# Eight-core displaced attention: the maxima of tile 0 made in the projection stage

### Which function is being tuned?

```python
def _lofi(x, Wl_q, Wl_kv, Wl_proj, bl_proj):          # 6 heads of 32, x is group-normalised
    q = (x.reshape(Bx, N, C) @ Wl_q)...               # N = 96*96 = 9216 queries
    xp = x.reshape(Bx, H // 2, 2, W // 2, 2, C).mean(axis=(2, 4))
    kv = (xp.reshape(Bx, M, C) @ Wl_kv)...            # M = 48*48 = 2304 keys
    attn = jnp.einsum('bhnd,bhmd->bhnm', q, k) * SCALE
    attn = jax.nn.softmax(attn, axis=-1)
    out = jnp.einsum('bhnm,bhmd->bhnd', attn, v)
    return out.transpose(0, 2, 1, 3).reshape(Bx, N, L_DIM) @ Wl_proj + bl_proj
# layer 0: x + concat(window attention, _lofi) of the group-normalised x
# layer 1: x + displaced depthwise 5x5 convolution of the group-normalised x
```

### What was edited?

Tile 0 has its maxima made in `low_projections`. Its q rows (chunk 0 of head 0) and, after every chunk, the k rows of head 0 are copied inside SBUF from the staging tiles into `q_ring` and `k_ring`, which are now allocated for both stages. Behind units 1 to 6 of chunk s + 1, PE makes two 384-key products of chunk s into a pair of PSUM banks (`max_unit0`), and VectorE reduces them together (`read_unit0`); the units of the last chunk and `split_max0` follow at the end. The two new double banks of PSUM come from the unit ring, which goes from eight banks to four. The low part of x moves from GpSimd to VectorE, the 2x2 sums move from VectorE to GpSimd. Global attention begins with moving the maxima of tile 0, loads q for tiles 1 to 3 and only v for head 0, and makes 10 units (of tile 1) before the first score. 1575 units are left for it; the places with ten units are now pairs 3, 12 and 21.

```diff
@@ -549,13 +549,16 @@
     MEAN = 1 / W_UP / WN
     BANK = 512
     QN = TOK // BANK
-    RING = 8
+    RING = 4
+    QB = TOK // LANES
+    MAX_FROM = 1
     units = [("q", mt, i) for mt in range(MT) for i in range(QN)] + [("k", mt, 0) for mt in range(MT)] + [("v", 0, i) for i in range(2)]
     UNITS = len(units)
     LOW_UNITS = [n for n, u in enumerate(units) if u[0] != "v"]
     NL = len(LOW_UNITS)
     K_AT = units.index(("k", 0, 0))
     AHEAD_AT = (2, 3, 5)
+    LOW_AT = (3, 4, 6)
     POOLED_AT = 1
     KV_LOADS = 2 * MT + WT
...
         v_st = sb("v_st", [LANES, WT, HD])
+        part0 = sb("part0", [LANES, QB, CHUNKS])
+        tile0 = sb("tile0", [LANES, 32])
+        rows0 = sb("rows0", [LANES, 32])
         ring_ps = ctx.enter_context(nc.psum_tensor("lring_ps", [LANES, RING, BANK], f32))
+        max0_ps = ctx.enter_context(nc.psum_tensor("max0_ps", [LANES, 2, 2, BANK], f32))
         x_loaded, xn_done, xh_done, xl_done = [sem(f"lx_loaded{i}") for i in range(2)], sem("lxn_done"), sem("lxh_done"), sem("lxl_done")
...
                     sp.wait_ge(dve_evac, left_low(UNITS * s + QN * (mt + 1) - 1))
+                    if s == 0 and mt == 0:
+                        for row, part in ((0, 0), (D, 0), (2 * D, 1)):
+                            sp.dma_start(q_ring[row:row + D, 0, :], q_st[0:D, 0, part, :]).then_inc(q0_in, 16)
...
                         sp.dma_start(dst, q_st[:, mt, part, :]).then_inc(q_saved, 16)
                 sp.wait_ge(dve_evac, NL * (s + 1))
+                for row, part in ((0, 0), (D, 1), (2 * D, 0)):
+                    sp.dma_start(k_ring[row:row + D, 0, s * WIN:(s + 1) * WIN], k_st[0:D, 0, part, :]).then_inc(k0_in, 16)
                 for mt in range(MT):
                     for part in range(2):
...
+            def max_unit0(s, j):
+                n = QB // 2 * s + j
+                if j == 0:
+                    pe.wait_ge(k0_in, 48 * (s + 1))
+                    pe.wait_ge(q0_in, 48)
+                if n >= 2:
+                    pe.wait_ge(max0_read, n - 1)
+                for i in range(2):
+                    last = nc.tensor.matmul(max0_ps[:, n % 2, i, 0:WIN], q_ring[0:3 * D, 0, (2 * j + i) * LANES:(2 * j + i + 1) * LANES],
+                                            k_ring[0:3 * D, 0, s * WIN:(s + 1) * WIN], start=True, stop=True)
+                last.then_inc(max0_filled, 1)
             with pe.If(roles["tensor"] == LOW):
                 for s in range(CHUNKS):
@@ -660,6 +687,10 @@
                             pe.wait_ge(ph_done, s + 1)
                             pe.wait_ge(pl_done, s + 1)
                         unit(s, n)
+                        if s > 0 and 0 <= n - MAX_FROM < QB // 2:
+                            max_unit0(s - 1, n - MAX_FROM)
+                for j in range(QB // 2):
+                    max_unit0(CHUNKS - 1, j)
...
                     act.wait_ge(q_saved, 16 * 2 * MT * s)
+                    act.wait_ge(q0_in, 48)
                 elif s > 0:
                     act.wait_ge(kv_saved, 16 * KV_LOADS * s)
+                    act.wait_ge(k0_in, 48 * s)
                 if kind == "q":
...
@@ -709,43 +742,43 @@
         @block.gpsimd
         def _(pool):
-            def low_part(s, ct):
-                pool.wait_ge(xh_done, CT * s + ct + 1)
-                nc.gpsimd.tensor_tensor(xl[:, s % 2, ct, :], xn[:, ct, :], xh[:, s % 2, ct, :], ALU.subtract).then_inc(xl_done, 1)
-            with pool.If(roles["gpsimd"] == LOW):
-                for s in range(CHUNKS):
-                    for ct in range(CT):
-                        low_part(s, ct)
-        @block.vector
-        def _(dve):
-            def normalise(s, ct):
-                if s >= 1:
-                    dve.wait_ge(x_loaded[s % 2], 16 * CT * ((s + 1) // 2))
-                if s >= 1:
-                    dve.wait_ge(xh_done, CT * (s - 1) + ct + 1)
-                    dve.wait_ge(xl_done, CT * (s - 1) + ct + 1)
-                    dve.wait_ge(summed, (WN - 1) * CT * s)
-                normalise_piece(nc, xn[:, ct, :], x_ring[:, s % 2, ct, :], mean_rstd, ct, IMW).then_inc(xn_done, 1)
             def window_sums(s, ct):
                 base = (WN - 1) * (CT * s + ct)
                 view = xn[:, ct, :].rearrange("p (i w) -> p i w", i=WN)
                 for i in range(1, WN):
                     if i == 1:
-                        dve.wait_ge(xn_done, CT * s + ct + 1)
+                        pool.wait_ge(xn_done, CT * s + ct + 1)
                         if s > 0:
-                            dve.wait_ge(pl_done, s)
+                            pool.wait_ge(pl_done, s)
                     else:
-                        dve.wait_ge(summed, base + i - 1)
+                        pool.wait_ge(summed, base + i - 1)
                     first = view[:, 0] if i == 1 else pool4[:, ct, :]
-                    nc.vector.tensor_tensor(pool4[:, ct, :], first, view[:, i], ALU.add).then_inc(summed, 1)
+                    nc.gpsimd.tensor_tensor(pool4[:, ct, :], first, view[:, i], ALU.add).then_inc(summed, 1)
+            with pool.If(roles["gpsimd"] == LOW):
+                for s in range(CHUNKS):
+                    for ct in range(CT):
+                        window_sums(s, ct)
+        @block.vector
+        def _(dve):
+            def normalise(s, ct):
+                if s >= 1:
+                    dve.wait_ge(x_loaded[s % 2], 16 * CT * ((s + 1) // 2))
+                if s >= 1:
+                    dve.wait_ge(xh_done, CT * (s - 1) + ct + 1)
+                    dve.wait_ge(xl_done, CT * (s - 1) + ct + 1)
+                    dve.wait_ge(summed, (WN - 1) * CT * s)
+                normalise_piece(nc, xn[:, ct, :], x_ring[:, s % 2, ct, :], mean_rstd, ct, IMW).then_inc(xn_done, 1)
+            def low_part(s, ct):
+                dve.wait_ge(xh_done, CT * s + ct + 1)
+                nc.vector.tensor_tensor(xl[:, s % 2, ct, :], xn[:, ct, :], xh[:, s % 2, ct, :], ALU.subtract).then_inc(xl_done, 1)
...
@@ -766,21 +799,48 @@
                                                          ALU.mult, ALU.subtract)
                 ins.then_inc(dve_evac, 1)
+            def read_unit0(s, j):
+                n = QB // 2 * s + j
+                dve.wait_ge(max0_filled, n + 1)
+                nc.vector.tensor_reduce(part0[:, 2 * j:2 * j + 2, s], max0_ps[:, n % 2, :, 0:WIN], AX.X, ALU.max).then_inc(max0_read, 1)
+            def split_max0():
+                dve.wait_ge(max0_read, QB // 2 * CHUNKS)
+                dve.wait_ge(split0, 1)
+                nc.vector.tensor_reduce(tile0[:, 0:QB], part0[:, :, :], AX.X, ALU.max).then_inc(split0, 1)
...
+                nc.vector.transpose(rows0[:, :], tile0[:, :]).then_inc(split0, 1)
...
+                nc.vector.tensor_scalar(max_split[:, 0, :], rows0[:, :], -1.0 / step_value, None, ALU.mult).then_inc(split0, 1)
...
+                nc.vector.scalar_tensor_tensor(max_split[:, 1, :], rows0[:, :], -1.0 / step_value, max_split[:, 0, :],
+                                               ALU.mult, ALU.subtract).then_inc(split0, 1)
+                dve.wait_ge(split0, 5)
             with dve.If(roles["vector"] == LOW):
+                nc.vector.memset(tile0[:, :], 0.0).then_inc(split0, 1)
                 for ct in range(CT):
                     normalise(0, ct)
+                for ct in range(CT):
+                    low_part(0, ct)
                 for s in range(CHUNKS):
-                    for ct in range(CT):
-                        window_sums(s, ct)
                     for n in LOW_UNITS:
                         if n in AHEAD_AT and s + 1 < CHUNKS:
                             normalise(s + 1, AHEAD_AT.index(n))
+                        rest(s, n)
+                        if n in LOW_AT and s + 1 < CHUNKS:
+                            low_part(s + 1, LOW_AT.index(n))
                         if n == POOLED_AT:
                             pooled_low(s)
-                        rest(s, n)
-def global_attention(nc, roles, q_dram, k_dram, v_dram, m_dram, att_dram, att_early):
+                        if s > 0 and 0 <= n - MAX_FROM < QB // 2:
+                            read_unit0(s - 1, n - MAX_FROM)
+                for j in range(QB // 2):
+                    read_unit0(CHUNKS - 1, j)
+                split_max0()
...
@@ -822,9 +882,9 @@
     WIDE_AT = 2
     QB_PATTERN = 4
     MAXU = QB // QB_PATTERN * PERIOD * len(PATTERN)
-    MAX_FIRST = MAXU + 2 * PERIOD
-    CATCH_UP = 3
-    MAX_AHEAD = MAX_FIRST + 3 * PERIOD
+    MAX_UNITS = MAXU * (TILES - 1)
+    MAX_FIRST = 2 * PERIOD
+    EXTRA_AT = (3, 12, 21)
     assert MAXU == PERIOD * PAIRS
     MAX_AT = {0: 1, 2: 2, 4: 1, 5: 1}
...
@@ -922,9 +979,8 @@
         def max_units(t, pair):
             n = PAIRS * t + pair
-            extra = [min(3, (m + 8) // 9) for m in (n, n + 1)]
-            first = MAX_FIRST + PERIOD * (n + extra[0])
-            return range(min(first, MAXU * TILES), min(first + PERIOD * (1 + extra[1] - extra[0]), MAXU * TILES))
```

(121 more changed lines are left out.)

### Where does the old version spend its time?

How to read it: one execution, slowest core, us unless ns; L and a number is a source line. 1 busy time by engine, 2 the same in 40 slices (tenths; PEclk the granted TensorE clock), 3 DMA queues, 4 the chain that set the end, 5 groups by cost and what they waited for, 6 DMA issues and landing times. The chain is left out here.

```text
span 1833.3 us, 28558 instructions; the slowest of 8 cores (580.2 to 1833.3 us)
## 1 busy us (share of the span) xinstructions
PE 1646.6 (90%) x10794; PEld 645.5 (35%) x10794; DVE 1485.2 (81%) x2195; ACT 1155.1 (63%) x2196; POOL 1386.6 (76%) x674
## 2 busy tenths in 40 slices
PE   0198869999999999999999999999999999998567
PEld 0155513333333333333333333333333333332147
DVE  7688588777898888998889988989989899881184
ACT  1244305556677777777777777777777777767552
POOL 3244203668899999998999999999899999889440
PEclk9977757778899999999999999999999999999878
DMA  9645315878899999999999999999999999999487
GB/s 286 223 143 168 84 36 104 164 147 169 177 194 191 206 200 201 201 194 201 202 198 201 200 203 202 200 200 197 205 195 201 201 199 197 202 200 198 100 241 155
DMA packets 110027, 338.42 MB, mean 185 GB/s; under 512 B 48570, under 2 KB 55514, under 8 KB 108634
## 3 DMA queue, kind: packets, MB, share of 16 engines
q0 software_dynamic: 45936, 250.89, 70.2%
q1 hardware_dynamic: 63722, 84.74, 16.2%
q10 hardware_dynamic: 224, 0.88, 0.1%
HBM read 59.72 MB, written 25.88 MB: 47 GB/s over the span
## 5 line engine op out<-in xcount | busy, mean ns | idle before, releaser
L1237 DVE TENSOR_REDUCE part_max<-max_ps 128x1 f32<-128x512 f32 (+2 forms) x1620 | 1186.4, 790 | 170.3 <-PE max_ps L1022 165.7
L1111 ACT ACTIVATE probs<-score_ps 128x512 f32<-128x512 f32 x1944 | 1002.7, 606 | 397.6 <-PE score_ps L1035 388.5
L1174 POOL TENSOR_TENSOR prob_sum<-prob_sum,probs 128x1536 f32<-128x1536 f32 x247 | 995.7, 4031 | 5.9 <-DMA probs<-probs 5.9
L1022 PE MATMUL max_ps<-k_ring,q_ring 96*128 96x512 f16 (+1 forms) x2160 | 659.5, 374 | 32.7 <-DVE part_max L1237 14.8
L1035 PE MATMUL score_ps<-q_ring,k_ring 98*128 98x512 f16 x1944 | 657.6, 389 | 12.0 <-ACT probs L1111 6.1
L1159 POOL DMA_DIRECT2D probs<-probs x319 | 411.5, 1305 | 150.8 <-PE out_ps L1046 137.3
L1046 PE MATMUL out_ps<-probs,v_ring 128*32 128x384 f32 x5184 | 496.6, 502 | 0.0
L1035 PEld LDWEIGHTS score_ps<-q_ring,k_ring 98*128 98x128 f16 x1944 | 189.2, 98 | 508.8 <-ACT probs L1111 304.4
L1022 PEld LDWEIGHTS max_ps<-k_ring,q_ring 96*128 96x128 f16 x2160 | 211.2, 99 | 234.0 <-DVE part_max L1237 37.5
L1046 PEld LDWEIGHTS out_ps<-probs,v_ring 128*32 128x32 f32 x5184 | 137.0, 110 | 222.4 <-issue 151.3
L1174 POOL TENSOR_TENSOR prob_sum<-probs 128x1536 f32<-128x1536 f32 x36 | 126.0, 3501 | 43.5 <-issue 43.2
(11 more groups left out here) (142 smaller groups left out, 777.1 us busy)
## 6 DMA issues: line engine op xcount, KB each, us to landing
probs<-probs POOLq DMA_DIRECT2D x319, 768.0 KB, 8.3
pieces<-x SPq DMA_DIRECT2D x9, 1536.0 KB, 22.0
x_ring<-x SPq DMA_DIRECT2D x18, 768.0 KB, 6.9
q_ring<-q_parts SPq DMA_DIRECT2D x108, 96.0 KB, 6.3
q_parts<-q_st SPq DMA_DIRECT2D x24, 288.0 KB, 3.1
attention_out<-o_norm SPq DMA_DIRECT2D x36, 192.0 KB
att_late<-attention_out SPq DMA_DIRECT2D x4, 1152.0 KB, 18.8
xb<-x_mine SPq DMA_DIRECT2D x6, 576.0 KB, 20.5
```

Source lines behind the costliest of these rows:

```text
L1022: last = nc.tensor.matmul(max_ps[:, b, to:to + n], q_ring[0:3 * D, t % SLOTS, qb * LANES:(qb + 1) * LANES], k_ring[0:3 * D, t // CHUNKS % ...
L1111: nc.scalar.activation(probs[:, kb % RING, at:at + BANK], score_ps[:, n % SCORE_BANKS, :], ACT.Exp, scale=SCALE).then_inc(drained, 1)
L1174: nc.gpsimd.tensor_tensor(whole, first, slot(t, 2 * pair), ALU.add).then_inc(adds_done, 1)
L1237: nc.vector.tensor_reduce(out, src, AX.X, ALU.max).then_inc(last_read if ends_tile(g) else max_read, 1)
```

### What were the times without the change?

| | us |
|---|---|
| Median of 3 runs (1812.71 to 1865.92) | 1813.32 |
| The profiled execution, its own time | 1835.09 |
| Span of its slowest core (core 2), granted clock 0.934 | 1833.3 |
| Spans of cores 0, 4, 6 | 1831.6, 1810.2, 1808.7 |
| Core 2 busy: PE | 1646.6 (90%) |
| Core 2 busy: VectorE (DVE) | 1485.2 (81%) |
| Core 2 busy: GpSimd (POOL) | 1386.6 (76%) |
| Core 2 busy: ScalarE (ACT) | 1155.1 (63%) |
| L762, low half of a q unit on VectorE, x36 | 0.683 each |
| L715, low part of x on GpSimd, x18 | 3.219 each |
| L1237, read of a maximum unit on VectorE, x1620 | 0.790 each |

### What was predicted before the run?

The prediction took VectorE to bound the opening of global attention, with PE busy later. Opening -36, tail +4.5, five chunks +12, first and last chunk -3 gave about -23 us: 1790 us, range 1776 to 1808 us.

### Faster or slower?

The edit saved 0.74% of the run time.

The changed kernel takes 1802.59 us (median; 1797.69 to 1864.11), the kernel before 1814.28 us in the same comparison. The ratio is 0.9926, with a 95% interval of 0.9906 to 0.9947: 13 us faster. The profiled execution took 1797.69 us, its slowest core 1795.9 us. In some executions the cores of one die show a lower granted clock and take some per cent longer; the ratios and intervals here leave these out, the medians don't, and where one of them is profiled the text names the cores that were not affected.

What follows compares the result with a forecast made beforehand.

Steps and rivals of the forecast that it cites:

- The time after the first score is untouched: Later attention: PE busy 395.46 of 400 us and as many units left, so the end moves with the first score.
- The opening shrinks from 43 to 7 us, -36 us: Opening of global attention: first maximum read to first exponential falls from 43 to about 7 us, with ten units ahead.
- Tail of the projections, +4.5 us: End of projections: last chunk's key copies (about 2 us), six reads and a split (about 1 us) start attention 4.5 us later.
- Maxima sent ahead of the q loads, cancelled by the k loads that are gone: Start of attention: moving tile 0's maxima before the q loads is about cancelled by the missing k loads.
- The projections, +12 us for the chunks with reads and -3 us for first and last: +9 us: Projections: five chunks at 26 us instead of 23.6 us add 12 us; the first and last give 3 us back.
- The sum for one chunk: VectorE in a projection chunk: 21.3 us of work, 2 to 3 us of stalls, 2 us of refilling, giving 26 us.
- the -3 us: Projections: the first and the last chunk give 3 us back against the +12 us of five chunks.
- Exchange of low parts and sums: Projection chunk on VectorE: nine sums (1.15 us for two) leave, three low parts at about 1.75 us come.
- The strongest rival of the forecast: Projections: four-bank ring and VectorE-GpSimd stalls stretch each of six chunks by 8 us, ending about 1830 us; slower by over 2%: 0.04.

### Why was the prediction right in direction and range, and too large in size?

The forecast was 1790 us, 23 us faster, in 1776 to 1808 us; the kernel took 1802.59 us, 13 us faster (ratio 0.9926, interval 0.9906 to 0.9947). Making tile 0's maxima ahead of attention takes 35.4 us off the opening. The same change gives 26.4 us back before the first exponential (0.3 + 17.7 + 5.2 + 3.2 us), most of it because VectorE, which reads the maxima, has little free time in the projections.

- **The time after the first score is untouched.** This step held: PE stays the limit (495.02 busy of 500 us after), and the units left are as many. It isn't quite exact: first to last exponential went from 1418 to 1413 us on cores 4 and 6. From the first exponential on, core 4 of the changed kernel ran 21 of them in 17 us where 13 ran before; over 200 us it is 264 against 258, about 4 us at the later pace of 0.72 us for one (500 us for 697). On core 6 it is only 264 against 263 over 200 us. The rows of core 4, before and then after (window, its length, ScalarE busy with exponentials and their number, granted clock):

```profile
276.30:293.30 17.00, 7.37 (x13) 0.56 0.00 0
```

```profile
264.60:281.60 17.00, 11.50 (x21) 0.82 0.34 69
```

In both kernels PE was at its lower level (a granted clock of 0.50 is 1.2 GHz) at the first exponential. Before, it had idle time for 12 us more (busy 3.48, 3.36 and 3.79 of 4 us) and the clock rose only between 288 and 292 us, 12 to 16 us behind the first exponential; in the changed kernel PE was busy all the time from 264 us on, and the clock rose between 268 and 272 us, 3 to 7 us behind it. The change also moved the first double portion of units from pair 0 to pair 3; clock and portion weren't separated. Nor is the 5 us firm: with the same code for attention, but no maximum units in the projections, cores 0 and 2 took 1419 and 1417 us from first to last exponential.

- **The opening shrinks from 43 to 7 us, -36 us.** Held: from PE's first maximum unit to the first exponential it went from 44.0 to 8.6 us, -35.4 us.

- **Tail of the projections, +4.5 us.** Nearly held: +5.2 us. After the last low half of k, the copies of k into `k_ring` keep VectorE waiting 3.65 us (about 2 us was put down for them), then come six reads in 5.58 us and the split.

- **Maxima sent ahead of the q loads, cancelled by the k loads that are gone.** Missed: it was put at nothing and measured +3.2 us. From the stage's start to PE's first maximum unit it was 5.5 us before and 8.7 us after. With tile 1's q load put in front of the maxima it was 3.9 us, and the first exponential came 3.5 us sooner after the stage's start. So moving the maxima ahead costs 4.8 us, and the missing loads of k and of tile 0's q rows give back only 1.6 us. In the time of that kernel, 1802.96 us (ratio 0.9955, 0.9932 to 0.9977), the 3.5 us aren't seen.

- **The projections, +12 us for the chunks with reads and -3 us for first and last: +9 us.** This is the term that was mis-sized; it measured +17.7 us. That the reads lengthen the chunk was right: with the units taken out of the projections and the rest of the change kept, a chunk took 23.9 us in place of 27.4 us, the stage 139.4 us in place of 154.2 us, and the kernel 1785.77 us (ratio 0.9836, 0.9806 to 0.9866). Without the exchange of low parts and sums the units cost the same, 27.0 us a chunk for 23.6 us.

The sum for one chunk had 21.3 us of work, 2 to 3 us of stalls (an operation of VectorE taking longer beside GpSimd) and 2 us of waits: 26 us. By duration the work was right, 21.2 us, but neighbours overlap by some 0.07 us each, 1.4 us in all, which the sum left out. The stalls were right (two normalisations at 2.65 and 2.18 us for 1.26 us, a low part at 2.10 us for 1.74 us: 2.7 us). What failed was the wait: 4.9 us, not 2 us. The kernel before already had 4.5 us of waits in every chunk (core 2):

```profile
161.59 0.69 DVE L762 SCALAR_TENSOR_TENSOR q_st<-lring_ps,q_st 96x512 f16<-96x512 f32 x1 [1.71 <-ACT q_st L677]
...
167.36 0.69 DVE L762 SCALAR_TENSOR_TENSOR q_st<-lring_ps,q_st 96x512 f16<-96x512 f32 x1 [0.25 <-ACT q_st L677]
169.21 0.69 DVE L762 SCALAR_TENSOR_TENSOR q_st<-lring_ps,q_st 96x512 f16<-96x512 f32 x1 [1.17 <-ACT q_st L677]
...
175.79 1.02 DVE L765 SCALAR_TENSOR_TENSOR k_st<-lring_ps,k_st 96x384 f16<-96x384 f32 x2 [1.32 <-ACT k_st L679]
```

Most of the waiting lies at the border between chunks, where VectorE has nothing to do. The last low part of a chunk must be done before PE can begin the next one. PE, idle for 2.42 us until then, runs that first unit at the lower clock (0.57 granted from 216 to 220 us; nine products in 3.8 us, where the next unit takes 1.95 us). Then ScalarE takes it out before VectorE gets it. Of the six reads behind units 1 to 6 only the last lies at that border, where the wait went from 5.19 us (without the units) to 3.22 us; one more fills the wait before the first k unit (1.32 to 0.46 us); and the wait before the second q unit grew from 0.70 to 1.26 us. So only 2.3 us of waits were filled, against 5.8 us of reads and added stalls.

The size of the -3 us failed too. First and last chunk gave nothing back: on core 4 they took 0.7 and 1.9 us longer, and the four between them 15.1 us. In the last one PE sets the pace, a q unit every 2.27 us, its two maximum products among them.

- **Exchange of low parts and sums.** The prediction booked it as nearly neutral, 5.25 us of low parts for 5.1 us of sums. Nearly right: alone, it made a chunk 0.3 us longer and the kernel 4 us slower (ratio 1.0024, 1.0012 to 1.0037). Undone within the changed kernel it gave a chunk of 27.0 us for 27.4 us, and 1798.74 us (ratio 0.9906, 0.9878 to 0.9935). It did make the stalls lighter: they were 4.5 us a chunk in the kernel before (a normalisation at 4.04 us for 1.26 us, a sum at 2.23 us for 0.55 us), 2.0 us with the exchange alone and 2.7 us in the changed kernel. But the waits took it back: with the exchange alone they went from 4.5 to 7.3 us a chunk, since the sums had filled VectorE's time at the border (the wait there went from 1.7 to 5.2 us). The strongest rival of the forecast, that stalls and the four-bank ring add 8 us a chunk, didn't happen: with ring, copies and exchange but no units a chunk takes 23.9 us.

So the main cause of the outcome is an overlap that was only partly one: 35.4 us leave a stretch in which VectorE was the limit, but 14.8 us of them come back in the projections, a stretch in which VectorE is the limit as well (154.2 us of projections with the units, 139.4 us without). Another 11.6 us come back as tail, transfers and what exchange, ring and copies add. That leaves 9.0 us up to the first exponential, and with the 5 us behind it and the 1 us at the end, 13 us. That the total lay within the range owes something to this: the misses of +8.7 us in the projections and +3.2 us at the opening were in part offset by some 4 us that the prediction had at nothing.

### What carries over to other kernels?

Work moved off a critical stretch is free only if the engine that does it waits at the place where it is put; so count that engine's waits in the new stage, and look at where they lie, before booking the work as hidden. Here 7.2 us of waits a chunk stood against 5.3 us of reads, and still only 2.3 us were filled, since most of the waiting (5.2 us) lay at the border between chunks. When a stage is opened by a queue of transfers, try the one that the first instruction needs in front, and look at the stage's own stretch besides the time: here 3.5 us were saved in the stretch and none were seen in the time.

### What was not expected of the hardware?

GpSimd's small operations didn't slip in between VectorE's here. A sum of 128x384 that took 1.00 us beside a low half and a read of PSUM took 6.61 us beside two low parts. Timeline of GpSimd of core 4 in the changed kernel, for the chunk shown above:

```profile
199.33 1.00 POOL L758 TENSOR_TENSOR pool<-lxn 128x384 f32<-128x384 f32 x1 [9.72 <-DVE lxn L264]
...
203.37 6.61 POOL L758 TENSOR_TENSOR pool<-lxn 128x384 f32<-128x384 f32 x1 [0.49 <-DVE lxn L264]
```

By its record it began 0.44 us before the first low part (203.81 us) and ended only at 209.98 us, 1.3 us after the second. Between the two, VectorE read PSUM for 1.46 us (205.48 to 206.94 us) and the sum still didn't get through. The normalisation that began at 209.47 us, while GpSimd went on with its sums, took 2.18 us for 1.26 us, so there VectorE was the slower one. The Trainium skill, page "SBUF — State Buffer", section "Who interferes with whom", says that a VectorE instruction with two SBUF inputs contends with a GpSimd instruction that reads SBUF, that the ports they share are an exclusive lock, and that issue order decides who blocks. This trace agrees that the two contend (a low part has two inputs in SBUF; 6.61 us for 1.00 us). By recorded starts the sum came first and yet was the one held up, so it doesn't bear the order out; but the recorded spans of GpSimd are rough, and no run here shows when the sum took the ports.
